# Rounding the cross queries inside the attention instead of in the quantising stage

**Profile.** One profiled execution on the slowest core, in us unless ns is written; L12 is line 12 of the kernel. 1 busy time (PEld: TensorE's weight loads), 2 busy tenths in 40 slices (PEclk: granted clock), 3 DMA queues, 4 the chain that ended last, 5 costly groups with the idle time before them and its releaser, 6 DMA issues. The chain is left out here.

```text
span 2837.2 us, 45373 instructions
## 1 busy us (share of the span) xinstructions
PE 2468.7 (87%) x15672; PEld 2093.2 (74%) x15672; DVE 1886.4 (66%) x3149; ACT 1552.8 (55%) x3866; POOL 1086.8 (38%) x1213
## 2 busy tenths in 40 slices
PE   4888701499999999999999969994999899999998
PEld 3555500399999998888888858873899778888886
DVE  5788777588788877676766669773999732221223
ACT  1899856477777767676766644220777622121211
POOL 1344331266566666555655500341343311111111
PEclk7899955699999999999999989996999999999999
DMA  2111156744434434343333035433321041213112
GB/s 93 35 46 46 38 197 222 252 134 127 136 122 134 136 114 127 112 126 111 105 105 99 21 113 156 104 98 112 96 76 39 17 164 65 104 60 104 60 60 89
DMA packets 205330, 294.66 MB, mean 104 GB/s; under 512 B 45264, under 2 KB 136016, under 8 KB 196816
## 3 DMA queue, kind: packets, MB, share of 16 engines
q1 hardware_dynamic: 205104, 291.77, 31.8%
HBM read 228.68 MB, written 63.05 MB: 103 GB/s over the span
## 5 line engine op out<-in xcount | busy, mean ns | idle before, releaser
L1255 PE MATMUL at_pq_ps<-pw_w_hi,at_xq 128*128 128x512 f32 x512 | 215.0, 420 | 64.0 <-DMA at_xq<-xs 55.1
L2556 POOL TENSOR_TENSOR s_a_r<-s_a_f,s_a_r 128x512 fp32r<-128x512 f32 x64 | 82.6, 1291 | 458.9 <-ACT s_a_r L2635 458.9
L1424 ACT ACTIVATE at_e<-at_s_ps,at_nmax 128x256 f32<-128x256 f32 x512 | 237.2, 489 | 1.2 <-DVE at_nmax L1591 1.2
L2718 DVE TENSOR_TENSOR s_a_f<-s_g_s,s_u_ps 128x512 f32<-128x512 f32 x64 | 44.0, 687 | 286.2 <-PE s_u_ps L2587 264.3
L1434 ACT CAST at_pT_hi<-at_pT_ps 128x1024 fp32r<-128x1024 f32 x128 | 130.4, 1019 | 183.1 <-PE at_pT_ps L1338 183.1
L1484 POOL TENSOR_TENSOR at_q_rs<-at_q_var,at_half 128x4 f32<-128x4 f32 x128 | 128.7, 1005 | 251.4 <-DVE at_q_var L1547 251.4
L1591 DVE TENSOR_REDUCE at_nmax<-at_s_ps 128x4 f32<-128x1024 f32 x128 | 156.8, 1225 | 88.4 <-PE at_s_ps L1321 82.8
L1491 POOL TENSOR_TENSOR at_k_rs<-at_k_var,at_half 128x2 f32<-128x2 f32 x128 | 145.8, 1139 | 158.8 <-DVE at_k_var L1554 158.7
L1255 PE MATMUL at_pq_ps<-pw_w_lo,at_xq 128*128 128x512 f32 x512 | 204.9, 400 | 0.0
L2576 PE MATMUL s_g_ps<-ff_xT,s_w 128*128 128x512 f32 x768 | 191.9, 399 | 9.5 <-DVE s_w L2646 9.5
L2587 PE MATMUL s_u_ps<-ff_xT,s_w 128*128 128x512 f32 x768 | 189.1, 395 | 0.0
(11 more groups left out here) (290 smaller groups left out, 7744.9 us busy)
## 6 DMA issues: line engine op xcount, KB each, us to landing
at_xkv<-xs SPq DMA_DIRECT2D x64, 1024.0 KB, 5.0
at_xq<-xs SPq DMA_DIRECT2D x64, 512.0 KB, 3.8
ff_xT<-xnT SPq DMA_DIRECT2D x32, 1024.0 KB, 6.6
xs<-qi_xo SPq DMA_DIRECT2D x32, 512.0 KB, 4.2
cat<-at_cat SPq DMA_DIRECT2D x128, 128.0 KB, 1.8
s_yb<-cat SPq DMA_DIRECT2D x64, 256.0 KB, 2.9
s_raw<-in_wproj SPq DMA_DIRECT2D x32, 256.0 KB, 3.3
xnT<-s_xT SPq DMA_DIRECT2D x16, 512.0 KB, 3.9
```

The costliest lines, as they stand in the source:

```text
L1255: last = nc.tensor.matmul(pq_ps[j][:, :], xq[d % NX][:, k, tok], w[:, par, k, 0:QC], start=(k == 0 and y == 0), stop=(k == KB - 1 and y == 1))
L1424: last = nc.scalar.activation(e[u][:, i, :], s_ps[:, i, :], ACT.Exp, bias=nmax[u][:, i:i + 1], accum_out=den[u][:, i:i + 1])
```

**Starting point.**

| What | Value |
| --- | --- |
| time, median of three | 2842.41 us |
| profiled execution | 2838.98 us, span 2837.2 us |
| busy over the span | PE 87%, DVE 66%, ACT 55%, POOL 38% |
| quantising stage: first issue of a load, first block scaled | 358.30 us, 378.10 us |
| attention: first issue of a load, first matmul | 522.75 us, 526.49 us |
| first clip in the quantising stage, last block rounded | 381.61 us, 516.99 us |
| ScalarE, one block: scale (L1027), magnitude (L1034) | 774 ns, 619 ns |
| weight split: ScalarE, VectorE (from 371.67 us on) | 5.85 us, 7.12 us |

**Task.**

```python
def _div_clamp_fp8(x, scale):
    y = jnp.clip(x.astype(jnp.float32) / scale, -FP8_MAX, FP8_MAX)
    y = y.astype(jnp.bfloat16).astype(jnp.float32)
    return _fp8_roundtrip(y)
...
ln_out = _ln(hidden_states, ln_w, ln_b)
q = _fp8_linear_pertensor(ln_out, wq, wq_scale, q_in_scale).reshape(b, s, g, hpg, d)
q = _ln(q, qln_w, qln_b)
k = _fp8_linear_pertensor(ln_out, wk, wk_scale, k_in_scale).reshape(b, s, g, d)
...
core = _gqa(q, k, v).reshape(b, s, nh * d)
qx = _fp8_linear_pertensor(ln_out, wqx, wqx_scale, qx_in_scale).reshape(b, s, g, hpg, d)
qx = _ln(qx, qxln_w, qxln_b)
kvx = jnp.einsum('bsi,oi->bso', cond, w_kv_x)
kx, vx = jnp.split(kvx, 2, axis=-1)
...
xout = _gqa(qx, kx, vx).reshape(b, s, nh * d)
```

**Modification.** The quantising stage rounds three inputs and not four. The fourth, the cross queries, is only scaled to bfloat16 (`scale_cross`) and stored as `y3`. The blocks are handled in pairs, 128 by 1024 at a time except for the scaling; three pairs are in flight where four blocks were. The split of the first weights moves from ahead of the blocks into the first group, and the next context load is issued behind the store of the second input and the context stores, not behind the third input's store. In the self half of the attention, VectorE and ScalarE round one batch of `y3` in two of every eight iterations, and SyncE stores it into `xs` in float32. There are five output buffers (NCAT) instead of six.

```diff
 def quantise_inputs(...):
-    K, BUF = 4, 4
+    K, BUF, H = 4, 3, KB // 2
...
-        ITEMS = [(n, i, k) for n in range(NTG) for i in range(K) for k in range(KB)]
-        AHEAD = 2
+        ITEMS = [(n, i, h) for n in range(NTG) for i in range(K - 1) for h in range(H)]
+        PER = (K - 1) * H
+        AHEAD = 1
...
             for n in range(NTG):
-                for i in range(K):
+                for i in range(K - 1):
                     store(n, i)
                     if i == 0 and n + 2 < NTG:
                         load_rows(n + 2)
                     if i == 1:
                         store_context(n)
-                    if i == 2 and n + 1 < NTG:
-                        load_context(n + 1)
+                        if n + 1 < NTG:
+                            load_context(n + 1)
+                store_cross(n)
...
+            def scale_cross(n, k):
+                if n >= 2:
+                    act.wait_ge(y3_out[n % 2], 16 * HB * (n // 2))
+                last = affine(y3[:, n % 2, k, :], n, K - 1, k)
+                if k == KB - 1:
+                    last.then_inc(y3_ready, 1)
...
             normalise(0)
-            for s in range(KB):
-                W.split_high(act, s)
...
                 if q < total:
-                    n, i, k = ITEMS[q]
-                    if i == 1 and k == 0:
-                        high_context(n)
-                    if i == 2 and k == 0 and n + 1 < NTG:
+                    n, i, h = ITEMS[q]
+                    if i == 1 and h == 0 and n + 1 < NTG:
                         normalise(n + 1)
                     scale(q)
+                    if i == 0 and h == 1:
+                        high_context(n)
                 if q >= AHEAD:
                     magnitude(q - AHEAD)
+                if q < total:
+                    if i >= 1:
+                        scale_cross(n, 2 * (i - 1) + h)
+                    if n == 0 and q < KB:
+                        W.split_high(act, q)
...
 def attend(...):
-    NX, NKV, NV, NCAT = 3, 4, 3, 6
+    NX, NKV, NV, NCAT = 3, 4, 3, 5
...
+        def query_step(n):
+            octet, i = divmod(n - 6, NB)
+            return 2 * octet + (0, 3).index(i) if 0 <= octet < PAIRS and i in (0, 3) else None
...
+                if kind:
+                    sp.wait_ge(y3q_out, 16 * b + 16)
                 sp.dma_start(xq[d % NX][:, :, :].bitcast(F32), xs_d[kind, b, :, 0, :, :]).then_inc(xq_in[d % NX], 16)
...
             for n in range(DUS + 3):
                 load_query(n + 3)
                 load_weights(weight_step(n))
+                store_cross_query(query_step(n))
                 store(n - 3, 1)
...
+            def clip_cross_query(b):
+                if b is None:
+                    return
+                dve.wait_ge(y3_in, 16 * b + 16)
+                nc.vector.tensor_scalar(y3[:, :, :], y3[:, :, :], FP8_MAX, -FP8_MAX, ALU.min, ALU.max).then_inc(y3_clipped, 1)
+
+            def round_cross_query(b):
+                if b is None:
+                    return
+                dve.wait_ge(y3c_ready, b + 1)
+                wait(dve, y3q_out, 16 * b)
+                nc.vector.scalar_tensor_tensor(y3t[:, :, :], y3c[:, :, :], FP8_SUB, y3[:, :, :], ALU.max, ALU.subtract
+                                               ).then_inc(y3t_ready, 1)
+                dve.wait_ge(y3t_ready, b + 1)
+                nc.vector.scalar_tensor_tensor(y3t[:, :, :], y3c[:, :, :], FP8_SUB, y3t[:, :, :], ALU.max, ALU.subtract
+                                               ).then_inc(y3q_ready, 1)
```

More of the change, by code:

```diff
@@ L884, with quantise_inputs @@
 RAWS = 4
-def quantise_inputs(nc, x_d, cols_d, ctx_d, xs_d, W):
+def quantise_inputs(nc, x_d, cols_d, ctx_d, xs_d, y3_d, W):
     EPS, J = 1e-5, TG // P
-    K, BUF = 4, 4
+    K, BUF, H = 4, 3, KB // 2
     HB = TG // SEQ
@@ L902, in quantise_inputs @@
         ident = m.sb("ident", [P, P])
-        yb, c = m.sb("yb", [P, BUF, TG], BF16), m.sb("c", [P, BUF, TG], BF16)
-        t = [m.sb(f"t{i}", [P, TG]) for i in range(2)]
-        xo = m.sb("xo", [P, K, KB, TG])
+        yb, c = m.sb("yb", [P, BUF, 2, TG], BF16), m.sb("c", [P, BUF, 2, TG], BF16)
+        t = [m.sb(f"t{i}", [P, 2, TG]) for i in range(2)]
+        xo = m.sb("xo", [P, K - 1, KB, TG])
+        y3 = m.sb("y3", [P, 2, KB, TG], BF16)
         craw = m.sb("craw", [P, KB, TG])
@@ L913, in quantise_inputs @@
         normed, xT_done = m.sem("normed"), m.sem("xT_done")
-        y_ready, yb_ready, c_ready, t_ready, quantised = (
-            m.sem(n) for n in ("y_ready", "yb_ready", "c_ready", "t_ready", "quantised"))
-        xo_out = [m.sem(f"xo_out{i}") for i in range(K)]
+        y_ready, yb_ready, c_ready, t_ready, quantised, y3_ready = (
+            m.sem(n) for n in ("y_ready", "yb_ready", "c_ready", "t_ready", "quantised", "y3_ready"))
+        xo_out = [m.sem(f"xo_out{i}") for i in range(K - 1)]
+        y3_out = [m.sem(f"y3_out{i}") for i in range(2)]
         ctx_in, ctx_hi, ctx_split, ctx_out = (m.sem(n) for n in ("ctx_in", "ctx_hi", "ctx_split", "ctx_out"))
@@ L934, in load_context, with store, store_cross @@
                              ).then_inc(ctx_in, 16)
[L936 to L940, removed]
             def store_context(n):
                 sp.wait_ge(ctx_split, n + 1)
[L944 to L947, removed]
+                for b in range(HB):
+                    s = slice(b * SEQ, (b + 1) * SEQ)
+                    sp.dma_start(xs_d[1, HB * n + b, :, 1, :, :], f32(c_hi[:, :, s])).then_inc(ctx_out, 16)
+                    sp.dma_start(xs_d[1, HB * n + b, :, 2, :, :], c_lo[:, :, s]).then_inc(ctx_out, 16)
+            def store(n, i):
+                sp.wait_ge(quantised, n * PER + (i + 1) * H)
+                for b in range(HB):
+                    sp.dma_start(xs_d[0, HB * n + b, :, i, :, :], xo[:, i, :, b * SEQ:(b + 1) * SEQ]).then_inc(xo_out[i], 16)
+            def store_cross(n):
+                sp.wait_ge(y3_ready, n + 1)
+                for b in range(HB):
+                    sp.dma_start(y3_d[HB * n + b], y3[:, n % 2, :, b * SEQ:(b + 1) * SEQ]).then_inc(y3_out[n % 2], 16)
             load_rows(0)
@@ L962, in _ @@
                         store_context(n)
-                    if i == 2 and n + 1 < NTG:
-                        load_context(n + 1)
-            for i in range(K):
+                        if n + 1 < NTG:
+                            load_context(n + 1)
+                store_cross(n)
+            sp.wait_ge(ctx_out, 32 * HB * NTG)
+            for i in range(K - 1):
                 sp.wait_ge(xo_out[i], 16 * HB * NTG)
-            sp.wait_ge(ctx_out, 32 * HB * NTG)
+            for i in range(2):
+                sp.wait_ge(y3_out[i], 16 * HB * NTG // 2)
         @block.gpsimd
@@ L984, in inverse_deviation @@
                 nc.gpsimd.tensor_tensor(shift[:, :], nmu[:, :], rstd[:, :], ALU.mult).then_inc(shift_ready, 1)
+            inverse_deviation(0)
+            for s in range(KB):
+                W.centre(pool, s)
             def split_context(n):
@@ L990, in split_context @@
                 nc.gpsimd.tensor_tensor(c_lo[:, :, :], craw[:, :, :], f32(c_hi[:, :, :]), ALU.subtract).then_inc(ctx_split, 1)
-            inverse_deviation(0)
-            for s in range(KB):
-                W.centre(pool, s)
             for n in range(NTG):
@@ L1005, in _ @@
                 if n >= 2:
-                    pe.wait_ge(y_ready, (n - 1) * K * KB)
+                    pe.wait_ge(y_ready, (n - 1) * PER)
+                    pe.wait_ge(y3_ready, n - 1)
                 for k in range(KB):
@@ L1020, in normalise, with affine @@
                 last.then_inc(normed, 1)
+            def affine(dst, n, i, k):
+                act.wait_ge(xT_done, n * KB + k + 1)
+                return nc.scalar.activation(dst, xT_ps[KB * (n % 2) + k][:, :], ACT.Identity, bias=a_b[:, i, k:k + 1],
+                                            scale=a_w[:, i, k:k + 1])
             def scale(q):
-                n, i, k = ITEMS[q]
-                act.wait_ge(xT_done, n * KB + k + 1)
+                n, i, h = ITEMS[q]
                 if q >= BUF:
                     act.wait_ge(t_ready, q - BUF + 1)
-                nc.scalar.activation(yb[:, q % BUF, :], xT_ps[KB * (n % 2) + k][:, :], ACT.Identity, bias=a_b[:, i, k:k + 1],
-                                     scale=a_w[:, i, k:k + 1]).then_inc(y_ready, 1)
+                for a in range(2):
+                    last = affine(yb[:, q % BUF, a, :], n, i, 2 * h + a)
+                last.then_inc(y_ready, 1)
             def magnitude(q):
@@ L1033, in magnitude @@
                     act.wait_ge(quantised, q - BUF + 1)
-                nc.scalar.activation(c[:, q % BUF, :], yb[:, q % BUF, :], ACT.Abs, scale=2.0 ** 20).then_inc(c_ready, 1)
+                nc.scalar.activation(c[:, q % BUF, :, :], yb[:, q % BUF, :, :], ACT.Abs, scale=2.0 ** 20).then_inc(c_ready, 1)
+            def scale_cross(n, k):
[4 more added lines that the diff above has]
```

(49 more changed lines are left out.)

**Predicted.** A loop through three units was taken to bound the quantising stage, TensorE the attention; loops of 15 + 1.9 + 17.5 = 34.4 us against 36.3, less last-group stores, net 2 to 6 us: 2838 us, 2824 to 2849.

**Effect.** The kernel needs nearly the same time, 0.3% less.

The changed kernel took 2833.20 us (median of ten runs, 2829.45 to 2835.85), the kernel before, measured beside it, 2841.15 us (2837.34 to 2845.09). The ratio is 0.997, with a 95% interval of 0.9961 to 0.9980: 8 us faster, 5.7 to 11 by the interval.

A forecast was written before the change was run, and what follows sets the result against it.

The forecast's parts named there:

- The saved rounding mostly turns into a longer context wait: Quantising stage: 5.6 us of VectorE rounding saved per token group mostly becomes longer ScalarE waiting for the context load.
- forecast 34.4 us apart: Quantising stage, one context cast to the next: 15 + 1.9 + 17.5 = 34.4 us, against 36.3 us before.
- counted as 17.5 us: Quantising loop after the cast: GpSimd subtracts for 4.5 us, then ten VectorE passes and four clips take 13 us.
- counted as 5.6 us: SyncE's queue: the context load stands behind the second input's store and four context stores for 5.6 us.
- 9.4 us was counted: Quantising loop: the context load takes 9.4 us to arrive (445.45 to 454.87), part of about 15 us.
- Three loops give 5 to 6 us back, the last group's stores take some again, 2 to 6 us net: Quantising stage: three loops gain 5 to 6 us; 4.5 MB of bunched last stores cost a few; net 2 to 6.
- Almost no cost in the attention: Attention: some 3 us more VectorE in each of eight iterations, nearly free because TensorE was busy all 245 us.
- The slower way: Attention: rounding passes hold up chains feeding TensorE, 24 us less 4 gained, 2862 us; slower by over 0.3% given 0.12.
- the forecast's picture of the loop: Quantising stage: a loop through three units, with ScalarE's 7.50 us context wait made by where SyncE's queue stands.
- a stall of 4.5 us: Quantising stage after the cast: VectorE's two-byte passes stall while GpSimd subtracts for 4.5 us.

**Why the prediction was right, and where it missed.**

The forecast was 2838 us, 2824 to 2849, most likely within 0.3%, with 2 to 6 us gained. Measured were 2833.2 us against 2841.2 us, a ratio of 0.997 (0.9961 to 0.9980), so the gain of 8 us is somewhat larger than forecast and lies right at the 0.3% bound: on which side of it the ratio fell is chance.

**The main cause.** The quantising stage before the attention works in four groups, and its loop runs through the context: its load, its cast on ScalarE, the rounding of the following inputs, and again the load, which SyncE issues only when its turn in the queue has come. The change moves that load one place up, and this is what shortened the stage. With those lines moved alone in the kernel before, the stage took 158.4 us, in the changed kernel 158.9 us, in the kernel before 164.4 us; the time was 2835.8 us, a ratio of 0.9982 (0.9973 to 0.9991), that is 4.7 us gained of the 8 us, with an interval that meets that of the whole change.

The profiled pair says the same part by part. From the first context store issued to the context load issued took 7.2, 7.7 and 7.3 us before and 4.7, 5.5 and 4.6 us in the changed kernel, 7.5 us less over three loops. The second of them, before and in the changed kernel:

```profile
437.72 0.79 SPq L946 DMA_DIRECT2D xs<-qi_c_hi  x1
445.45 1.30 SPq L933 DMA_DIRECT2D qi_craw<-in_ctxT  x1
```

```profile
436.11 0.94 SPq L943 DMA_DIRECT2D xs<-qi_c_hi  x1
441.60 1.29 SPq L936 DMA_DIRECT2D qi_craw<-in_ctxT  x1
```

The load then took 1.8 us less in all from its issue to the cast. The stretch from a cast to the next context store, where fewer blocks would have to show, grew instead, from 19.15 us both times (418.57 to 437.72 and 454.87 to 474.02) to 20.4 and 20.2 us (415.70 to 436.11 and 450.58 to 470.75). The work taken off VectorE brought nothing by itself: with the fourth input's 16 blocks left out of the rounding and all else kept, the kernel took 2840.98 us against 2840.54 us.

**"The saved rounding mostly turns into a longer context wait": right.** ScalarE waited 38.3 us for three context loads where it had waited 20.1 us. The casts were forecast 34.4 us apart and stood at 34.9 and 32.8 us, against 36.3 and 35.4 us before. The stretch from the end of a cast to the second input's stores, counted as 17.5 us, took 17.3 us (417.60 to 434.90). From these stores to the load, counted as 5.6 us, took 5.6 and 6.7 us (402.16 to 407.76, 434.90 to 441.60). The load took 7.9 to 9.0 us from its issue to the cast (9.4 us was counted, from the trace of before).

**"Three loops give 5 to 6 us back, the last group's stores take some again, 2 to 6 us net": the net fits the stage, its parts were otherwise.** The stage gave 5.5 us. Counted from its start, the second cast came 3.1 us earlier (1.9 us was forecast for each loop), and the two spacings behind it gave 1.4 and 2.6 us, 7.1 us in all. That first loop gained by the load's place as well: the second input's stores were issued at 402.03 us before and at 402.16 us in the changed kernel, the load at 410.21 and 407.76 us, so up to these stores the moved split of the weights and the pairs together neither cost nor gave anything. What was taken back, 1.6 us, was not the stores' doing. In the last group it took 2.8 us longer from the cast to the first context store, which waits for the second input (20.1 against 17.3 us), while the stretch of stores from there to the attention's first load took 1.3 us less (13.9 against 15.2 us). Their ends, before and in the changed kernel:

```profile
507.54 0.81 SPq L946 DMA_DIRECT2D xs<-qi_c_hi  x1
522.75 0.33 SPq L1197 DMA_DIRECT2D at_xq<-xs  x1
```

```profile
503.47 0.81 SPq L943 DMA_DIRECT2D xs<-qi_c_hi  x1
517.42 0.34 SPq L1233 DMA_DIRECT2D at_xq<-xs  x1
```

**"Almost no cost in the attention": right, with a wrong figure in it.** The prediction gave an iteration as 30.6 us; it is 16.3 us (one to the next at 740.03 and 756.31 us, in the profile of before, by the first inverse deviation of each). The eight roundings cost 3.4 us of VectorE each (3 us was forecast), yet the lead over the kernel before only went from 5.89 us (587.56 against 593.45) to 5.78 us (1061.75 against 1067.53, and still 1603.55 against 1609.33), 0.1 us in all. The slower way, eight times 3 us on TensorE's path for 2862 us, did not happen: TensorE was busy for all 245 us of the window from 810 us in both kernels, and VectorE went only from 200.3 to 209.2 us there.

**What the profiled pair adds.** These two executions differ by 3.1 us, not by 8. The lead of 5.8 us holds up to 1603.55 us of the changed kernel and shrinks to 2.7 us by the first load of the next stage (1660.95 against 1663.64), where the granted clock of TensorE was lower for one stretch of the changed kernel's run (0.67 of full speed, so partly at 1.2 GHz, partly at 2.4) than in the same stretch of before (1.00). Windows of 10 us, the changed kernel first:

```profile
1634.20:1644.20 10.00, 7.64 (x33) 6.75 (x32) 4.71 (x5) 4.34 (x13) 1.99 (x1) 0.67 0.05 16
```

```profile
1640.00:1650.00 10.00, 6.72 (x48) 5.83 (x47) 6.04 (x6) 5.30 (x14) 2.11 (x1) 1.00 0.11 29
```

A matmul of 256 columns took 0.28 us at the higher granted clock and 0.41 us in the window with 0.67. The order of work is the same in both, with TensorE idle 2.36 us ahead of each group of matmuls. The rounding does not decide it: from the attention's last inverse deviation of a query block (1615.86 us before, 1610.09 us changed) to the next stage's first load took 47.8 us before and 50.9 us in the changed kernel; in four more kernels that round in the old way it took 47.5, 48.0, 50.8 and 50.8 us, in two more that round in the new way 47.6 and 49.1 us. Whether it varies between executions of one kernel, single profiles do not show. The stage accounts for 5.5 of the 8 us, and the interval of 5.7 to 11 us nearly touches that. Where the rest lies, if it is more than chance, stays open.

**What remains of the forecast's picture of the loop.** It named the load as the wait. That was half of it. With the load issued early in the changed kernel, the cast waited 32.3 us for the stores of the context's single buffer instead, and the time fell only to 2826.9 us. With both stores and load issued as soon as the context was split, it fell to 2811.5 us and the stage to 137.5 us; the kernel before in that order took 2822.7 us. So the pairs, the missing fourth input and the moved split of the weights are together worth about 11 us there, and with the load alone early nothing (2826.9 us against 2824.4 us): only where the context's place in SyncE's queue no longer paces the groups.

That issuing early is what counts agrees with the Trainium skill, DMA: Bandwidth & Descriptors, Rules for kernel authors: "Issue the DMA early, do compute, wait on its semaphore late". In this case the early load alone took the kernel before from 2840.5 to 2824.4 us.

**What to carry to other kernels.**

When an engine that looks busiest gets less to do, ask first which loop sets the pace: here it ran from a store's turn in SyncE's queue over a load and a cast back to that store, and work outside this loop, 16 of 64 blocks, was worth nothing. In a queue that issues in order, a load stands behind every semaphore of the stores written ahead of it, so its place is a timing decision, and freeing one such wait shows the next: here the load, then the single buffer's stores, then the row load. Before moving work to another stage, move the transfer in the queue and read which wait ends the idle time then.

**What the runs showed of the hardware that was not expected.**

GpSimd's subtraction of 4.52 us held up a pass of VectorE until it was over. The pass, over two bfloat16 tiles of 128 by 1024, takes 1.21 us otherwise. It began 0.9 us after the subtraction, took 4.68 us and ended 1.1 us behind it; it took 4.67 or 4.68 us in each of the last three groups (from the timeline of the changed kernel, GpSimd and VectorE):

```profile
417.67 4.52 POOL L1003 TENSOR_TENSOR qi_c_lo<-qi_craw,qi_c_hi 128x2048 f32<-128x2048 f32 x1 [8.09 <-ACT qi_c_hi L1063]
```

```profile
418.58 4.68 DVE L1104 SCALAR_TENSOR_TENSOR qi_t<-qi_c,qi_yb 128x1024 f32<-128x1024 bf16 x1 [10.75 <-ACT qi_c L1050]
...
424.67 1.21 DVE L1104 SCALAR_TENSOR_TENSOR qi_t<-qi_c,qi_yb 128x1024 f32<-128x1024 bf16 x1
```

The forecast counted a stall of 4.5 us. The trace shows that it falls on a single pass, the first one after the wait; ending 1.1 us behind the subtraction, with 1.21 us of work of its own, that pass got hardly anywhere beside it. A clip, which reads one tile, was held too: with the context's stores and loads issued as soon as it is split, one clip of the changed kernel took 4.72 us instead of 0.42 us, beside a subtraction of 5.01 us that began at 467.79 us:

```profile
468.36 4.72 DVE L1103 TENSOR_SCALAR qi_yb<-qi_yb 128x1024 bf16<-128x1024 bf16 x1
```

The Trainium skill, GPSIMD Engine Reference, Specifications, says that the two engines share their SBUF interfaces and that VectorE instructions with two SBUF inputs contend for them; the trace of the changed kernel agrees, with 4.68 us beside the subtraction against 1.21 us for the same pass without it.

The pace of SyncE's issues also changed with what went before. From the first of the four context stores to the transfer issued behind them took 4.6 to 5.5 us in the changed kernel, where two stores stood directly ahead (403.11 to 407.76, 436.11 to 441.60 and 470.75 to 475.39), and 3.2 us where only the context load stood directly ahead (416.57 to 419.82, in the changed kernel with the context's stores and load issued as soon as it is split). That more transfers in flight make the issue slower would fit this; no run tested it.
